# Last stage of an embedding, attention and expert kernel: indices handed back earlier, scores with fewer products, two experts of four gated on ScalarE

**Profiler page.** One profiled execution on the slowest core, in us unless ns is written; L12 is line 12 of the kernel. 1 busy time (PEld: TensorE's weight loads), 2 busy tenths in 40 slices (PEclk: granted clock), 3 DMA queues, 4 the chain that ended last, 5 costly groups with the idle time before them and its releaser, 6 DMA issues.

```text
span 2972.7 us, 49675 instructions
## 1 busy us (share of the span) xinstructions
PE 2129.6 (72%) x17296; PEld 1836.4 (62%) x17296; DVE 2293.1 (77%) x5796; ACT 891.9 (30%) x1556; POOL 1970.7 (66%) x1973
## 2 busy tenths in 40 slices
PE   0567765059888888888888788888888888878000
PEld 0456554048777777777777677777777677767000
DVE  9899999968777777777777777776777777777577
ACT  0355554132322322223222322223222322222132
POOL 6533330067777777777777777777777777777574
PEclk9966765579999999998899899998999899999555
DMA  3211111012222222222212222222122212221343
GB/s 82 61 25 27 27 27 38 19 48 55 52 48 50 54 46 48 51 47 52 45 48 52 52 45 48 45 52 52 45 48 52 52 45 48 51 46 42 105 118 87
DMA packets 172196, 151.38 MB, mean 51 GB/s; under 512 B 88720, under 2 KB 151104, under 8 KB 170720
## 3 DMA queue, kind: packets, MB, share of 16 engines
q1 hardware_dynamic: 93216, 109.06, 11.9%
q0 software_dynamic: 61536, 37.39, 8.5%
q10 hardware_dynamic: 17392, 4.35, 0.7%
HBM read 94.85 MB, written 55.80 MB: 51 GB/s over the span
## 4 chain that ended last, share of the span: by engine, by line
POOL 59%; issue 20%; DVE 16%; PE 3%; ACT 1%; DMA 1%; SPq 1%; POOLq 0%; DVEq 0%; ACTq 0%
POOL key_b L697 54%; DVE key_b L1078 5%; DVE key_a L1078 5%; POOL spare L718 4%; PE ps_sort L732 1%; PE ps_att L776 1%; DVE stats L1145 1%; DVE work L1068 1%; DVE key_a L1080 0%; SPq L522 0%; DVE mv L1148 0%; DVE key_b L1080 0%; DVE X L1139 0%; DVE key_b L1082 0%; ACT piece L943 0%
## 5 line engine op out<-in xcount | busy, mean ns | idle before, releaser
L697 POOL DMA_INDIRECT key_b<-node_table,src_i x1664 | 1633.0, 981 | 507.1 <-issue 507.1
L813 PE MATMUL ps_sort<-piece,work 128*128 128x256 bf16 x12288 | 1479.4, 281 | 14.7 <-DVE work L1222 14.7
L813 PEld LDWEIGHTS ps_sort<-piece,work 128*128 128x128 bf16 x12288 | 1241.1, 102 | 213.3 <-issue 31.0
L1235 DVE TENSOR_TENSOR shared<-ps_sort,low_mask 128x512 f32<-128x512 f32 x256 | 164.8, 685 | 333.9 <-PE ps_sort L813 333.8
L826 PE MATMUL ps_att<-big,w_s 128*128 (+1 forms) x512 | 192.8, 514 | 297.4 <-ACT hid L983 297.4
L972 ACT ACTIVATE ex<-expo 128x136 f32<-128x136 f32 x128 | 40.5, 316 | 1179.9 <-DVE expo L1296 1179.9
L1316 DVE TENSOR_TENSOR shared<-iota,shared 128x1024 bf16<-128x1024 bf16 x512 | 322.3, 686 | 0.0
L826 PEld LDWEIGHTS ps_att<-big,w_s 128*128 128x128 f32 x512 | 115.4, 250 | 330.2 <-ACT hid L983 315.4
L675 POOL DMA_INDIRECT shared<-vocabulary_rows,ids x128 | 151.6, 1184 | 238.3 <-DVE X L1139 186.9
L1222 DVE TENSOR_SCALAR work<-near_code 128x512 bf16<-128x512 bf16 x1024 | 230.4, 296 | 0.0
L975 ACT ACTIVATE orow<-run 128x340 f32<-128x340 f32 x128 | 128.6, 1005 | 280.6 <-DVE run L1308 280.6
(11 more groups left out here) (253 smaller groups left out, 2368.6 us busy)
## 6 DMA issues: line engine op xcount, KB each, us to landing
spare<-row_codes SPq DMA_DIRECT2D x128, 256.0 KB
key_b<-node_table,src_i POOLq DMA_INDIRECT x1664
slot_rows<-orow SPq DMA_DIRECT2D x128, 204.0 KB, 1.9
expert_rows<-y_out SPq DMA_DIRECT2D x64, 256.0 KB
big<-expert_rows SPq DMA_DIRECT2D x8, 2048.0 KB, 7.8
vocabulary_rows<-big SPq DMA_DIRECT2D x4, 1088.0 KB
result<-shared ACTq DMA_DIRECT2D x8, 512.0 KB, 5.7
shared<-vocabulary_rows,ids POOLq DMA_INDIRECT x128, 2.6
```

What stands on the lines that cost most here:

```text
L697: pool.indirect_dma_start(grow[:, i % GROW, c, :], None, table, bass.IndirectOffsetOnAxis(ap=gidx[:, i * CH + c:i * CH + c + 1], axis=0)). ...
L813: m = pe.matmul(ps_own[s][:, c, :], onehot[:, s, l, c * P:(c + 1) * P], piece[:, k, l, :, :].rearrange("p f l -> p (f l)"), start=(l == 0 ...
L1235: m = V.tensor_tensor(chosen[:, c:c + 2, :, :], ps_own[s][:, c:c + 2, :].rearrange("p c (f l) -> p c f l", l=L2), low_mask[:, c:c + 2, :]. ...
```

**Starting point.**

| | us |
|---|---|
| time, median of 3 | 2978.76 (2978.06 to 2978.88) |
| the profiled execution: time / span | 2974.47 / 2972.7 |
| busy: PE / DVE / ACT / POOL | 2129.6 / 2293.1 / 891.9 / 1970.7 |
| last stage, first gather to the end of the span | 2769.5 to 2972.7 |
| granted TensorE clock, mean | 0.84 |

**Computes.**

```python
h = take(W.T, x) * (x != 0)                       # 16,384 tokens of 64 values
h = h + attention(layernorm(h))                   # sigmoid attention within a row of 256 tokens
y = layernorm(h)                                  # then a graph attention picks the experts:
agg    = segment_sum(h_gat[src] * alpha, dst).reshape(M, HEADS * NUM_EXPERTS) + b_gat   # 16 values a token
scores = layernorm(agg, ln_gamma, ln_beta).reshape(M, HEADS, NUM_EXPERTS).mean(1)       # 4 a token
topk_s, topk_i = top_k(scores, 2)
w = softmax(topk_s)
out = sum over e of gate_e * (gelu(y @ W1[e] + b1[e]) @ W2[e] + b2[e])
return h + out
```

**Modification.** Four edits, all in the last stage except for one small sum made once. VectorE writes the next indices to `tidx` right after it has read the gathered sums, not near the end of the block. SyncE's load no longer waits for `tidx_ready` but for `out_ready`, the end of the block (a start value of 2 lets the first two loads through), and the store's wait is moved up by those 2. The scores apply the factor of the layer norm, and the sum of beta over the heads, after the sum over the heads, on 64 values a partition in place of 256, and the product by gamma and that sum stand ahead of the wait for the square root. ScalarE multiplies two experts' rows by their gates in place of one, VectorE two in place of three, and the residual is added to the first pair's sum before the wait for ScalarE.

```diff
@@ -132,6 +132,7 @@
         b2_s = sb("b2_s", [P, EX * D])
         att_s = sb("att_s", [P, 2, HE])
         gate_p = sb("gate_p", [P, 3, HE])
+        beta_sum = sb("beta_sum", [P, EX])
 
 
         ids = sb("ids", [P, NB], I32)
@@ -408,7 +409,7 @@
 
         block = ctx.enter_context(nc.Block())
 
-        TAIL = 28
+        TAIL = 27
 
         class Chain:
 
@@ -587,7 +588,7 @@
             with sp.Fori(0, NB // TB // 2) as i:
                 for s in range(2):
 
-                    sp.wait_ge(tidx_ready, i * 2 + (s + 1))
+                    sp.wait_ge(out_ready, i * 2 + (s + 1))
                     sp.dma_start(y_ring[:, s, :, :],
                                  yexp[:, bass.ds(i * (2 * TB) + s * TB, TB), :]).then_inc(y_loaded[s], 16)
 
@@ -1004,11 +1005,12 @@
 
                     act.wait_ge(gate_ready, i * 2 + (s + 1))
                     act.wait_ge(y_loaded[s], i * 16 + 16)
-                    for k in range(TB):
-                        m = act.activation(gated[:, k, EX - 1, :], y_ring[:, s, k, (EX - 1) * D:EX * D], ACT.Copy,
-                                           scale=gate[:, k, EX - 1:EX])
+                    for e in range(EX - 2, EX):
+                        for k in range(TB):
+                            m = act.activation(gated[:, k, e, :], y_ring[:, s, k, e * D:(e + 1) * D], ACT.Copy,
+                                               scale=gate[:, k, e:e + 1])
                     m.then_inc(last_gated, 1)
-                    act.wait_ge(out_ready, i * 2 + (s + 1))
+                    act.wait_ge(out_ready, i * 2 + (s + 3))
                     act.dma_start(out_v[:, bass.ds(i * (2 * TB) + s * TB, TB), :], o_ring[:, s, :, :]
                                   ).then_inc(out_stored[s], 16)
             for s in range(2):
@@ -1165,6 +1167,8 @@
             pre.mark(V.memset(mx[:, 1, :, CH:CH + 1], -BIG))
             pre.mark(V.memset(run[:, 1, :, CH:CH + 1], 0.0))
             pre.mark(V.memset(endT[:, NB:NB + 32], 0))
+            dve.wait_ge(ffn_in, 16 * 3)
+            pre.mark(V.tensor_reduce(beta_sum[:, :], gate_p[:, 2, :].rearrange("p (h e) -> p e h", h=HD), AX.X, ALU.add))
 
             for k in range(2):
                 dve.wait_ge(piece_ready, k + 1)
@@ -1386,6 +1390,7 @@
 
             for s in range(2):
                 V.tensor_copy(tidx[:, s, :], endT[:, s * TB:(s + 1) * TB]).then_inc(tidx_ready, 1)
+            dve.sem_inc(out_ready, 2)
             tail = Chain(dve, dve_tail)
             hs = lambda t: t.rearrange("p k (h e) -> p k h e", h=HD)
             with dve.Fori(0, NB // TB // 2) as i:
@@ -1399,9 +1404,12 @@
                     tail.step(V.reciprocal(den[:, :, :], den[:, :, :]))
                     tail.step(V.tensor_tensor(agg[:, :, :, :], sums[:, :, :, 0:EX],
                                             den[:, :, :].unsqueeze(3).broadcast_to([P, TB, HD, EX]), ALU.mult))
+                    V.tensor_copy(tidx[:, s, :], endT[:, bass.ds(i * (2 * TB) + (2 + s) * TB, TB)]).then_inc(tidx_ready, 1)
+
                     ag = agg[:, :, :, :].rearrange("p k h e -> p k (h e)")
                     over_k = lambda v: v.unsqueeze(1).broadcast_to([P, TB, HE])
                     over_f = lambda v: v.unsqueeze(2).broadcast_to([P, TB, HE])
+                    over_e = lambda v: v.unsqueeze(2).broadcast_to([P, TB, EX])
                     tail.step(V.tensor_tensor(ag, ag, over_k(gate_p[:, 0, :]), ALU.add))
 
                     tail.step(V.tensor_reduce(red[:, 0, :], ag, AX.X, ALU.add))
@@ -1410,13 +1418,13 @@
                     tail.step(V.tensor_reduce(red[:, 0, :], sq[:, :, :], AX.X, ALU.add))
                     V.tensor_scalar(red[:, 2, :], red[:, 0, :], 1.0 / HE, LN_EPS, ALU.mult, ALU.add
                                     ).then_inc(tail_var, 1)
+                    tail.step(V.tensor_tensor(ag, ag, over_k(gate_p[:, 1, :]), ALU.mult))
+                    tail.step(V.tensor_reduce(sc4[:, :, :], agg[:, :, :, :].rearrange("p k h e -> p k e h"), AX.X, ALU.add))
                     dve.wait_ge(tail_std, i * 2 + (s + 1))
                     tail.step(V.reciprocal(red[:, 4, :], red[:, 3, :]))
-                    tail.step(V.tensor_tensor(ag, ag, over_f(red[:, 4, :]), ALU.mult))
-                    tail.step(V.tensor_tensor(ag, ag, over_k(gate_p[:, 1, :]), ALU.mult))
-                    tail.step(V.tensor_tensor(ag, ag, over_k(gate_p[:, 2, :]), ALU.add))
-
-                    tail.step(V.tensor_reduce(sc4[:, :, :], agg[:, :, :, :].rearrange("p k h e -> p k e h"), AX.X, ALU.add))
+                    tail.step(V.tensor_tensor(sc4[:, :, :], sc4[:, :, :], over_e(red[:, 4, :]), ALU.mult))
+                    tail.step(V.tensor_tensor(sc4[:, :, :], sc4[:, :, :],
+                                              beta_sum[:, :].unsqueeze(1).broadcast_to([P, TB, EX]), ALU.add))
 
                     pair = [P, TB, EX, EX]
                     other = sc4[:, :, :].unsqueeze(2).broadcast_to(pair)
@@ -1426,7 +1434,7 @@
                     dif_f = dif[:, :, :, :].rearrange("p k e o -> p k (e o)")
                     tail.mark(V.tensor_tensor(dif_f, dif_f, over_k(tie[:, :, :].rearrange("p e o -> p (e o)")), ALU.mult))
                     tail.step(V.tensor_tensor(agg[:, :, :, :], other, own, ALU.is_gt))
-                    V.tensor_tensor(sc4[:, :, :], sc4[:, :, :], red[:, 5, :].unsqueeze(2).broadcast_to([P, TB, EX]),
+                    V.tensor_tensor(sc4[:, :, :], sc4[:, :, :], over_e(red[:, 5, :]),
                                     ALU.subtract).then_inc(tail_sub, 1)
                     tail.step(V.tensor_tensor(dif_f, dif_f, ag, ALU.add))
                     tail.step(V.tensor_reduce(rank[:, :, :], dif[:, :, :, :], AX.X, ALU.add))
@@ -1435,25 +1443,22 @@
                     tail.step(V.scalar_tensor_tensor(gate[:, :, :], rank[:, :, :], 1.5, gate[:, :, :], ALU.is_lt, ALU.mult))
                     tail.step(V.tensor_reduce(red[:, 0, :], gate[:, :, :], AX.X, ALU.add))
                     tail.step(V.reciprocal(red[:, 1, :], red[:, 0, :]))
-                    V.tensor_tensor(gate[:, :, :], gate[:, :, :],
-                                    red[:, 1, :].unsqueeze(2).broadcast_to([P, TB, EX]), ALU.mult
-                                    ).then_inc(gate_ready, 1)
+                    V.tensor_tensor(gate[:, :, :], gate[:, :, :], over_e(red[:, 1, :]), ALU.mult).then_inc(gate_ready, 1)
                     dve.wait_ge(gate_ready, i * 2 + (s + 1))
 
                     dve.wait_ge(y_loaded[s], i * 16 + 16)
-                    for e in range(EX - 1):
+                    for e in range(EX - 2):
                         tail.mark(V.tensor_tensor(gated[:, :, e, :], y_ring[:, s, :, e * D:(e + 1) * D],
                                                 gate[:, :, e:e + 1].broadcast_to([P, TB, D]), ALU.mult))
-                    dve.wait_ge(dve_tail, tail.at + (tail.base + tail.n - 1))
+                    dve.wait_ge(dve_tail, tail.at + (tail.base + tail.n))
                     dve.wait_ge(out_stored[s], i * 16 + 16)
-                    tail.mark(V.tensor_tensor(o_half[:, 0, :, :], gated[:, :, 0, :], gated[:, :, 1, :], ALU.add))
-                    dve.wait_ge(dve_tail, tail.at + (tail.base + tail.n - 1))
+                    tail.step(V.tensor_tensor(o_half[:, 0, :, :], gated[:, :, 0, :], gated[:, :, 1, :], ALU.add))
+                    tail.step(V.tensor_tensor(o_half[:, 0, :, :], o_half[:, 0, :, :],
+                                              X[:, bass.ds(i * (2 * TB) + s * TB, TB), :], ALU.add))
                     dve.wait_ge(last_gated, i * 2 + (s + 1))
-                    V.tensor_copy(tidx[:, s, :], endT[:, bass.ds(i * (2 * TB) + (2 + s) * TB, TB)]).then_inc(tidx_ready, 1)
                     tail.step(V.tensor_tensor(o_half[:, 1, :, :], gated[:, :, 2, :], gated[:, :, 3, :], ALU.add))
-                    tail.step(V.tensor_tensor(o_half[:, 0, :, :], o_half[:, 0, :, :], o_half[:, 1, :, :], ALU.add))
-                    V.tensor_tensor(o_ring[:, s, :, :], o_half[:, 0, :, :],
-                                    X[:, bass.ds(i * (2 * TB) + s * TB, TB), :], ALU.add).then_inc(out_ready, 1)
+                    V.tensor_tensor(o_ring[:, s, :, :], o_half[:, 0, :, :], o_half[:, 1, :, :], ALU.add
+                                    ).then_inc(out_ready, 1)
                     assert tail.n - n0 == TAIL, tail.n - n0
                 tail.end_turn(NB // TB // 2)
```

**Forecast.** The prediction took GpSimd's gathers to set the pace of the last stage. Gathers -4, last block +1.4 and gap with moved load -1.5 were summed to -4 us, so 2974.8 us, range 2969.5 to 2980.

**Outcome.** Run time stayed within half a per cent, down by 0.35%.

The changed kernel took 2969.32 us (median of 7, 2966.20 to 2972.33) against 2978.88 us for the kernel before in the same comparison (2978.06 to 2982.16): a ratio of 0.9965, with an interval of 0.9953 to 0.9976. The forecast was 2974.8 us with a range of 2969.5 to 2980; the kernel gained 9.6 us where 4 were expected.

A forecast was written before the change was run, and what follows sets the result against it.

The forecast's parts named there:

- GpSimd sets the pace, and the early hand-back of the indices releases nothing: Last stage: GpSimd's gathers, 1.25 us apart, idle only for issue, 46.8 us over 128, so earlier indices free nothing short.
- The gathers, forecast -4 us: Last stage: products, not sums, stretch gathers; two VectorE products and smaller score products save about 0.6 us in seven blocks.
- VectorE's own work counts only in the last block: Last stage: as GpSimd sets the pace, VectorE's own work affects the time only in the last of eight blocks.
- The gap and the moved load, -1.5 us as a weighed sum: GpSimd's 6.22 us gap beside a load may shrink, -6 at most; later load may delay rows, +3; weighed about -1.5.
- The last block, +1.4 us: Last of eight blocks: scores about 0.6 us shorter, gating 10.5 us in place of 8.5, net +1.4 us.
- The strongest other side: Last blocks: moved load and store delay rows 6 us or more, gap stays, gathers gain nothing: 2986 us; slower given 0.08.

**Why the prediction was wrong, and where it was right.**

**What moved the time.** The last stage fell from 203.2 to 194.2 us. Its pace is set by GpSimd's 128 gathers, and the main cause is that these are held less by VectorE: their busy time fell from 134.5 to 127.3 us, 7.2 of the 9.0. A gather that starts while VectorE runs an operation with two tensors as inputs is held until 0.12 us before that operation ends. With three gated products in a row, starting 1.14 to 1.18 us apart, one gather in each of seven blocks started 0.07 us into the third product and took 1.96 us instead of 0.94: 7.1 us in all. The change leaves two products, and this hold is gone. A further 4.4 us came from GpSimd's pauses, nearly all from one that shrank from 6.22 to 1.89 us when the load of the experts' rows no longer began ahead of it. 2.5 us were given back at the end: the last rows reached VectorE 1.1 us later, and the last block took 1.4 longer.

**GpSimd sets the pace, and the early hand-back of the indices releases nothing.** Right as far as it was tested. GpSimd never waited for indices before the change, nor when the load alone was moved there with the indices left late (its pauses were then 42.6 us over 128 gathers, all issue). The old place of the indices together with the longer gating of ScalarE was not tried.

**The gathers, forecast -4 us.** This is the step that failed: it measured -7.2. It rested on the reading that gathers are stretched by the products and not by the sums, and priced the gain at 0.6 us a block. Both were off. What counts is which two-input operation is running when a gather starts, and how much of it is left:

| gathers held by, us | before | after |
|---|---|---|
| third product | 7.1 | none |
| first product | 3.4 | 1.2 |
| sums | 0.2 | 2.4 |
| operations of the scores | 3.0 | 2.9 |

The third product cost 1.02 us a block, not 0.6. This part is not luck. The third product held one gather in each of seven blocks, 7.1 to 7.2 us, in all three kernels that had it: the kernel before, the same with only the load moved, and the changed kernel with the third product put back, where the gathers took 136.3 us, 9.0 more than in the changed kernel. The gathers come 1.25 us apart, so one that has passed the first product, or was released near its end, meets the third just after its start.

What the first product holds goes by phase, and here the change was lucky: 1.2 us, where four other kernels with two products had 2.9 to 6.4. The test by phase shows it. One operation of 0.26 us taken out of the changed kernel made the stage 4.7 us longer (198.9), two such added made it 3.2 longer (197.4), where a price per operation would have had the first shorter. With the old scores put back the gathers took 131.3 us, 4.0 more, because the products began some 0.8 us later and a gather fell into the first.

Sums hold gathers too, which the prediction denied: after the change one that started with 0.42 us of a sum left took 1.24 us, and such holds added 2.2 us. This part comes with the change: in all five kernels in which ScalarE gates two experts and VectorE two, sums held gathers for 2.4 to 2.6 us. The sums before had spared the gathers only because each of these happened to start in the last 0.16 us of a sum. The shorter scores took nothing out of the gathers, 3.0 us and 2.9.

**VectorE's own work counts only in the last block.** Wrong as well, and for the same reason: its work sets no pace, but it sets where the gathers meet the long operations. The operation of 0.26 us that was taken out moved the stage by 4.7 us.

The Trainium skill, page "SBUF — State Buffer", section "Who interferes with whom", states that a VectorE instruction with two SBUF inputs contends with a GpSimd instruction that reads SBUF, and that a tensor_reduce on trn2 never does. The traces agree on both: gathers that started inside a product or sum of two tensors were held, and 37 that started inside a TENSOR_REDUCE with over 0.2 us left took 0.01 us more at most.

**The gap and the moved load, -1.5 us as a weighed sum.** The gap is GpSimd's one long pause, ahead of the second gather of the last block. Two sides were named, a gap that may shrink by up to 6 and rows that land later, +3. The sum was too small, -3.3 came of it, and only one side held. The gap shrank by 4.3, and the rows landed earlier, not later: VectorE began 2.6 to 2.8 us after the last gather's start in six blocks where it had been 4.8 to 6.7, as the load now starts 1.9 us after the last gather of a block, where it had started between 4.8 us ahead of it and 0.3 after. The shift against VectorE's block was 3.8 us where some 5 were said. Only the last block's rows came 1.1 us later, with the result of the block before issued to its store 1.0 us ahead of the last gather and not 2.2. The load is the cause of the gap's length: moved alone in the kernel before it gave 2.03 us, and released 2.6 us earlier in the changed kernel it gave 4.71.

**The last block, +1.4 us.** Right: 22.7 became 24.1. ScalarE took 7.74 us for its two experts, and VectorE waited 2.83 us for it. The gating part took 1.9 us more where 2.0 was said (the prediction's own terms, 7.9 and two sums of 1.2, add up to 10.3 and not to 10.5; 10.3 was measured), and the scores 0.5 less where 0.6 was said.

**The range.** Neither miss alone leads out of it: with the gathers' term as measured the sum gives 2971.5 us, with the load's 2972.9. Both together give 2969.7, still just inside, and the measured time came 0.2 us below the range.

**The strongest other side** was 2986 us, rows delayed in the last blocks with the gap kept and no gain in the gathers. Of this only a delay of the last block's rows occurred, by 1.1 us where 6 were said.

One uncertainty stays. The time of the kernel before spread by up to 13 us in repeated runs of the later comparisons, and the last stage began up to 8.8 us later in some traces than in others, with nothing edited ahead of it there that could account for it. The stage readings are one trace each. The parts do not add: gating put back, the load released 2.6 us earlier and the old scores put back, one at a time, cost 6.4, 4.6 and 5.4 us of the stage, 16.4 in all for a gain of 9.0.

**What to carry to other kernels.**

Where GpSimd's gathers set the pace, look at each gather's start against the VectorE operation then running, not at how much VectorE works: in a loop whose phase is fixed by the gathers themselves, one unlucky start repeats in every turn. Long two-input VectorE operations back to back are the costly ones: here the third of three in a row held a gather in seven blocks of eight, so move one to ScalarE where it is idle. But expect that a small edit, even one that removes work, can shift the phase and change the result by some microseconds either way. Start a large load shortly after the last small transfer that something waits for, not ahead of it.

**What the hardware showed beyond expectation.**

- A gather that started inside a two-input VectorE operation was held until 0.12 us before that operation's end: 0.30 us for 0.42 left, 1.02 for 1.14. Over the eight traces of this study this fits all 404 gathers that started 0.046 us or more after the operation, with over 0.12 us left, to within 0.011 us. The other 35 started at most 0.044 us after the operation, and none of them took over 0.005 us more.
- In those 35 cases VectorE gave way instead, and only briefly: its operation ended as late as if it had begun 0.03 us after the gather's start, 0.03 to 0.08 us longer than usual. A gather that had run for 0.04 us or more when the operation began cost it nothing: such products and sums took 1.22 us, as without a gather.
- VectorE's TENSOR_REDUCE and RECIPROCAL, with one tensor as input, held no gather (0.01 us at most, 52 cases with over 0.2 us left).
- The second gather of the last block paused in every kernel, 1.65 to 2.03 us where the load of the experts' rows began after the first gather, and 4.71 and 6.22 where it had begun ahead of it. No packet of the instruction queues moved during the pause or in the 100 us before it in any trace, so none shows code being loaded there. Why this gather alone is open.
- Where a 2 MB load had begun at most 0.6 us after a gather of 128 rows, and was still moving, the rows landed 4.8 to 7.1 us after the gather's start, against 2.3 to 2.8 us where it began 1.8 us or more after it. In most of these cases a store of 0.5 MB began beside the load, and no run parts the two.
